# Attention recommender: other places for field copies, DNN products, row transposes and key copies, and the 64x64 tiles on the second layer

### What does this kernel compute?

```python
ids = x + OFFSETS                       # (2048, 24) into a table of 24000 x 128
e = emb_table[ids]
att = e
for l in range(3):
    Q, K, V = (att @ W[l] for W in (Wq, Wk, Wv))     # split into 2 heads of 64
    probs = softmax(einsum('bfhd,bghd->bhfg', Q, K))
    att = einsum('bhfg,bghd->bfhd', probs, V).reshape(B, F, E) + att
att_out = att.reshape(B, F * E) @ final_w
h = relu(e.reshape(B, F * E) @ W1 + b1)
h = relu(h @ W2 + b2)
return sigmoid(att_out + sigmoid(h @ W3 + b3))
```

### What was edited?

`HALVES` goes from layer 0 to layer 1: this layer's probabilities lie in two blocks of 64 rows instead of four of 32 in a 128-row block, and its `out_product` uses 64x64 tiles; layer 0's uses 128x64. The DNN products of a group move from `k == 5` to `k == 0` of the next round, between the residual products and the marks; their copy moves with them. The row transposes move ahead of the first keys product. On ACT the copy of the residual products stays in its place and the copy of the marks goes behind the exponentials; the field copies, both ahead of the exponentials of steps 1 and 4, go one each to the ends of steps 1 and 2 (4 and 5); the first keys copy goes ahead of the exponentials in steps 1 and 4, and behind the row copies in steps 0 and 3. `PAGE_FILL`, a number of empty semaphore instructions at the start of PE's program, goes from 96 to 61.

```diff
--- before.py
+++ after.py
@@ -58,8 +58,8 @@
 
 
 
-    HALVES = (0,)
-    PAGE_FILL = 96
+    HALVES = (1,)
+    PAGE_FILL = 61
 
     x_rows = x.rearrange("b f -> (b f)").rearrange("(c n p) -> n c p", c=NG // P, p=P)
     w1_v = W1.rearrange("(f e) h -> e f h", f=F)
@@ -249,6 +249,10 @@
         def next_step(i, k):
             return (i, k + 1) if k + 1 < NP else (i + 1, 0)
 
+        def dnn_there(i):
+
+            return not isinstance(i, int) or 1 <= i <= NI
+
         def turns(i, k):
 
             return [] if k % L or isinstance(i, int) and i >= NI else [NSET // 2 * (k // L) + s for s in range(2)]
@@ -345,12 +349,11 @@
                 if earlier:
                     pe.wait_ge(att_done[at(earlier[1])[0]], count(*earlier))
 
-                if k % L == 1:
-                    i0, k0 = back(i, k + 2, 0)
-                    if turns(i0, k0):
-                        pe.wait_ge(e_copied, i0 * NSET + turns(i0, k0)[-1] + 1)
-                    if there(i0, k0):
-                        pe.wait_ge(marks_copied, count(i0, k0) * 2)
+                i0, k0 = back(i, k + (2 if k % L == 1 else 1), 0)
+                if turns(i0, k0):
+                    pe.wait_ge(e_copied, i0 * NSET + turns(i0, k0)[-1] + 1)
+                if there(i0, k0):
+                    pe.wait_ge(marks_copied, count(i0, k0) * 2)
                 pe.sem_inc(out_free, 1)
                 for jt in range(JT):
                     if lay in HALVES:
@@ -384,13 +387,11 @@
                         inputs[lay][:, p, m, :], keys[:, :, m, :], start=True, stop=True)
                 last.then_inc(scores_done[lay], 1)
 
-            def mark_products(i, k):
+            def residual_products(i, k):
 
                 lay, p = at(k)
                 i1, k1 = back(i - 1, k + 1, 0)
                 pe.wait_ge(att_done[LASTL - 1], count(i1, k1))
-                earlier = full_before(i, k)
-                pe.wait_ge(values_copied[at(earlier[1])[0]], count(*earlier) * 2)
                 done = full_before(*back(i, k, 2))
                 pe.wait_ge(att_done[at(done[1])[0]], count(*done))
                 by_quad = inputs[lay][:, p, :, 0:F].rearrange("p (j q) f -> p q j f", q=QB)
@@ -400,6 +401,16 @@
                             residual_ps[q * Q:(q + 1) * Q, c, :], mark_w[:, H, :],
                             by_quad[:, q, c * (JT // 2):(c + 1) * (JT // 2), :], start=True, stop=True)
                 last.then_inc(marks_done, 1)
+
+            def mark_products(i, k):
+
+                lay, p = at(k)
+                if k == 0 and dnn_there(i):
+                    pe.wait_ge(dnn_copied, i)
+                else:
+                    earlier = full_before(i, k)
+                    pe.wait_ge(values_copied[at(earlier[1])[0]], count(*earlier) * 2)
+                by_quad = inputs[lay][:, p, :, 0:F].rearrange("p (j q) f -> p q j f", q=QB)
                 for h in range(H):
                     for q in range(QB):
                         last = nc.tensor.matmul(
@@ -408,8 +419,9 @@
                 last.then_inc(marks_done, 1)
 
             def dnn_product(i):
-                pe.wait_ge(fields_done, i * NSET + NSET)
-                earlier = full_before(i, NP - 1)
+
+                pe.wait_ge(fields_done, i * NSET)
+                earlier = full_before(i, 0)
                 pe.wait_ge(values_copied[at(earlier[1])[0]], count(*earlier) * 2)
                 for m in range(FM):
                     for q in range(QB):
@@ -431,13 +443,11 @@
                 lay, p = at(k)
                 if part:
                     pe.wait_ge(values_copied[lay], count(i, k) * 2 - 1)
-                elif k == NP - 1:
-                    pe.wait_ge(dnn_copied, i + 1)
-                elif k % L == 1:
-                    i0, k0 = back(i, k, 1)
-                    if there(i0, k0):
-                        pe.wait_ge(marks_copied, count(i0, k0) * 2)
+                elif k % L == 1 and there(*back(i, k, 1)):
+                    pe.wait_ge(marks_copied, count(*back(i, k, 1)) * 2)
                 else:
+                    if k == 1 and dnn_there(i):
+                        pe.wait_ge(dnn_copied, i)
                     earlier = full_before(i, k)
                     if earlier:
                         pe.wait_ge(values_copied[at(earlier[1])[0]], count(*earlier) * 2)
@@ -470,17 +480,18 @@
                 if there(i1, k1):
                     scores(i1, k1)
                 if lay == LASTL and there(i, k):
+                    residual_products(i, k)
+                if k == 0 and dnn_there(i):
+                    dnn_product(i)
+                if lay == LASTL and there(i, k):
                     mark_products(i, k)
-                if k == NP - 1 and there(i, k):
-                    dnn_product(i)
+                if turns(i, k):
+                    turn_rows(i, k)
                 if k % L == 2 and there(i3, k3):
                     out_product(i3, k3)
                 if there(i, k):
                     pe.wait_ge(low_done[lay], count(i, k))
                     keys_product(i, k, 0)
-                if turns(i, k):
-                    turn_rows(i, k)
-                if there(i, k):
                     if lay != LASTL:
                         values_product(i, k, 0)
                     keys_product(i, k, 1)
@@ -629,13 +640,15 @@
                         act.wait_ge(probs_turned[at(k2)[0]], count(i2, k2))
                 nc.scalar.activation(probs[:, k % 2, 0:G, 0:F], centred[:], ACT.Exp).then_inc(exp_done[lay], 1)
 
-            def copy_marks(i, k):
+            def copy_residual(i, k):
                 i3, k3 = back(i, k, L)
                 act.wait_ge(marks_done, count(i, k) * 2 - 1)
                 if there(i3, k3):
                     act.wait_ge(marked_done, count(i3, k3))
                 nc.scalar.copy(marks[:, G:GM, :].rearrange("p (c j) f -> p c (j f)", c=2),
                                residual_ps).then_inc(marks_copied, 1)
+
+            def copy_marks(i, k):
                 act.wait_ge(marks_done, count(i, k) * 2)
                 nc.scalar.copy(marks[:, 0:G, :].rearrange("p g f -> p (g f)"), marks_ps).then_inc(marks_copied, 1)
 
@@ -648,24 +661,28 @@
                 if there(i2, k2):
                     high_part(i2, k2)
                 if lay == LASTL and there(i, k):
-                    copy_marks(i, k)
-                if k == NP - 1 and there(i, k):
-                    act.wait_ge(dnn_done, i + 1)
-                    nc.scalar.copy(h1_part[:, bass.ds(i * GS, GS)], dnn_ps).then_inc(dnn_copied, 1)
-                if turns(*back(i, k, 1)):
-                    i0, k0 = back(i, k, 1)
-                    for s in turns(i0, k0):
-                        copy_fields(i0, s)
+                    copy_residual(i, k)
+                if k == 0 and dnn_there(i):
+                    act.wait_ge(dnn_done, i)
+                    nc.scalar.copy(h1_part[:, bass.ds(i * GS - GS, GS)], dnn_ps).then_inc(dnn_copied, 1)
+
+                if k % L == 1 and there(i, k):
+                    copy_keys(i, k, 0)
                 if there(i1, k1):
                     exponentials(i1, k1)
-                if there(i, k):
-                    copy_keys(i, k, 0)
+                if lay == LASTL and there(i, k):
+                    copy_marks(i, k)
                 for n, s in enumerate(turns(i, k)):
                     copy_rows(i, s, n)
                 if there(i, k):
+                    if k % L != 1:
+                        copy_keys(i, k, 0)
                     if lay != LASTL:
                         copy_values(i, k, 0)
                     copy_keys(i, k, 1)
+
+                if k % L and turns(i, k - k % L):
+                    copy_fields(i, turns(i, k - k % L)[k % L - 1])
 
             for lay in range(L):
                 act.wait_ge(w_turned, lay + 1)
```

### Where does the old version spend its time?

How to read it: one execution, slowest core, us unless ns; L and a number is a source line. 1 busy time by engine, 2 the same in 40 slices (tenths; PEclk the granted TensorE clock), 3 DMA queues, 4 the chain that set the end, 5 groups by cost and what they waited for, 6 DMA issues and landing times.

```text
span 1256.9 us, 62260 instructions
## 1 busy us (share of the span) xinstructions
PE 1179.4 (94%) x26847; PEld 1063.1 (85%) x26847; DVE 894.5 (71%) x1629; ACT 890.6 (71%) x1459; POOL 396.6 (32%) x424
## 2 busy tenths in 40 slices
PE   3689999999999999999999999999999999999986
PEld 2588888888888888888888888888888888888974
DVE  2357777777777777777777777777777777777863
ACT  2467777777777777777777777777777777777753
POOL 4623323322332332333243233323323323332000
PEclk9799999999999999999999999999999999999997
DMA  2211211211121121122112112111211211221110
GB/s 65 58 43 53 60 43 49 56 46 50 50 54 42 50 56 44 51 54 52 44 50 56 41 51 56 50 47 50 54 42 50 58 44 49 54 50 46 25 28 10
DMA packets 42685, 60.64 MB, mean 48 GB/s; under 512 B 18432, under 2 KB 20120, under 8 KB 42652
## 3 DMA queue, kind: packets, MB, share of 16 engines
q1 hardware_dynamic: 30364, 34.96, 11.3%
q0 software_dynamic: 12288, 25.19, 7.5%
HBM read 26.53 MB, written 0.01 MB: 21 GB/s over the span
## 4 chain that ended last, share of the span: by engine, by line
PE 80%; DVE 7%; ACT 6%; issue 4%; DMA 1%; SPq 0%; POOL 0%; ACTq 0%; DVEq 0%; POOLq 0%
PE keys_ps L425 25%; PE values_ps L445 15%; PE scores_ps L381 15%; PE out_ps L367 8%; PE out_ps L360 6%; ACT keys L618 3%; PE out_ps L460 3%; PE values_ps L405 3%; DVE row_max L712 3%; DVE centred L717 3%; ACT values L594 2%; PE out_ps L399 2%; PE values_ps L417 2%; DMA blocks<-probsT 1%; SPq L291 0%
## 5 line engine op out<-in xcount | busy, mean ns | idle before, releaser
L322 POOL DMA_INDIRECT rows<-in_L_rec_emb_table_dram,ids_now x384 | 387.3, 1009 | 688.9 <-PE out_ps L460 589.2
L618 ACT COPY keys<-keys_ps 128x768 f32<-128x768 f32 x384 | 306.8, 799 | 146.2 <-PE keys_ps L425 137.7
L445 PE MATMUL values_ps<-wv_sb,input 128*128 128x128 f32 x2048 | 277.5, 279 | 18.5 <-ACT values L594 18.3
L445 PEld LDWEIGHTS values_ps<-wv_sb,input 128*128 128x128 f32 x2048 | 262.1, 192 | 37.4 <-ACT values L594 36.8
L712 DVE TENSOR_REDUCE row_max<-scores_ps 128x16 f32<-128x384 f32 x192 | 106.7, 556 | 206.7 <-PE scores_ps L381 206.7
L425 PE MATMUL keys_ps<-high,mT_high 128*128 128x384 f32 x768 | 235.5, 388 | 13.8 <-DVE low L742 13.8
L425 PE MATMUL keys_ps<-low,mT_high 128*128 128x384 f32 x768 | 198.1, 340 | 0.1
L425 PE MATMUL keys_ps<-high,mT_low 128*128 128x384 f32 x768 | 198.0, 339 | 0.0
L742 DVE TENSOR_TENSOR low<-input,high 128x768 fp32r<-128x768 f32 x192 | 178.5, 930 | 6.0 <-ACT high L585 6.0
L594 ACT COPY values<-values_ps 128x512 f32<-128x512 f32 x256 | 150.5, 588 | 44.9 <-PE values_ps L445 33.1
L630 ACT ACTIVATE probs<-centred 128x384 f32<-128x384 f32 x192 | 101.0, 526 | 106.4 <-DVE centred L717 102.4
(11 more groups left out here) (91 smaller groups left out, 1081.9 us busy)
## 6 DMA issues: line engine op xcount, KB each, us to landing
blocks<-probsT SPq DMA_DIRECT2D x512, 64.0 KB, 2.0
rows<-in_L_rec_emb_table_dram,ids_now POOLq DMA_INDIRECT x384, 2.5
w_sb<-in_L_rec_W_dram SPq DMA_DIRECT2D x1, 384.0 KB
x_int<-in_r_x_dram SPq DMA_DIRECT2D x1, 192.0 KB, 2.5
wq_sb<-in_L_rec_Wq_dram SPq DMA_DIRECT2D x1, 192.0 KB
wk_sb<-in_L_rec_Wk_dram SPq DMA_DIRECT2D x1, 192.0 KB
wv_sb<-in_L_rec_Wv_dram SPq DMA_DIRECT2D x1, 192.0 KB
cst<-consts_dram SPq DMA_DIRECT2D x1, 145.5 KB, 3.0
```

Of the source, the lines that this page charges most:

```text
L322: nc.gpsimd.indirect_dma_start(out=rows[:, s * GPS + k, :], out_offset=None, in_=emb_table, in_offset=bass.IndirectOffsetOnAxis(ap=ids_now ...
L445: last = nc.tensor.matmul(values_ps[:, (jt % TV) * E:(jt % TV + 1) * E], inputs[lay][:, p, jt * QB:(jt + 1) * QB, :].rearrange("p b f -> p ...
L618: nc.scalar.copy(keys[:, h, :, :].rearrange("p b f -> p (b f)").rearrange("p (c n) -> p c n", c=2), keys_ps[:, h, :, 0:HALF]).then_inc(key ...
```

### What were the times without the change?

| | |
|---|---|
| median of 3 runs | 1257.03 us (1255.36 to 1261.22) |
| the profiled execution, its span | 1258.75 us, 1256.9 us |
| PE / DVE / ACT / POOL busy | 94% / 71% / 71% / 32% |
| chain that ended last | PE 80%, DVE 7%, ACT 6%, issue 4% |
| copy of values, ACT L594, 128x512 | 588 ns |
| exponentials, ACT L630, 128x384 | 526 ns |
| copy of the residual products, ACT L637, 128x192 | 0.32 us |
| DNN products, PE L417, 48 of a group, in the chain | 0.83 us |
| out_product L367 (128x64) and L360 (64x64), in the chain | 1.54 us, 1.08 to 1.15 us |

### What happened to the run time?

New time over old: 1.040, so slower.

The changed kernel takes 1308.6 us (median of 4 runs, 1305.5 to 1311.4) against 1257.85 us, a ratio of 1.040 (95% interval 1.037 to 1.044). That is 51 us more, and above the forecast range of 1257 to 1286 us.

A forecast was written before the change was run, and what follows sets the result against it. PE was taken to bound the steady state. From 1257 us, 16 us gained and 36 us of new waits (1.15 us a round, 31 rounds) gave 1277 us; the likeliest time was put at 1273 us, range 1257 to 1286.

The forecast's parts named there:

- the tiles changing places: 64x64 and 128x64 out_product tiles swapping layers: counted as nothing, since each layer has as many pages.
- the fill: PAGE_FILL at the start of PE's program: its change was counted as nothing.
- The keys copied ahead of the exponentials: First keys copy on ACT: gains 0.25 of PE's 0.35 us values wait, about 16 us in 62 half rounds.
- The DNN products and the marks one behind the other: At k = 0 the marks wait for the DNN copy, itself behind the residual copy: some 0.6 us added.
- The row transposes wait 0.55 us for the residual copy: Where there is no DNN, the transposes after the marks wait for the late residual copy: some 0.55 us added.

### Why was the prediction wrong?

The prediction forecast slower, which came true, but by 16 us (20 by its sum) instead of 51, and for reasons that are not the main one.

The main cause: the change puts the 64 short 64x64 products of layer 1 directly ahead of the 64 short scores products, at the time when GpSimd issues row gathers. PE then waits inside the scores for nothing that the profile names. They take 1.16 and 2.35 us in the two halves of a round instead of 0.82 and 0.82, 1.88 us a round, 58 us in 31 rounds; the other pieces of a round nearly cancel, and some 7 us come back ahead of and behind the rounds. With the tiles put back on layer 0 and the loop kept at its place, the changed kernel took as long as the one before (ratio 1.0006). With the tiles kept and the gathers of all groups but the first replaced by GpSimd memsets, so that all groups work on the first one's rows, it took 1255.8 us and the scores were at 0.82 us. With only the tiles moved, in the kernel before, the scores took 1.17 and 1.16 us and the kernel 1284.2 us. So the gathers are needed (without them the scores behind the 64x64 tiles are at 0.82 us), and the 64x64 tiles make the stretch regular: with the gathers and the order of the changed kernel but without these tiles the scores take 0.84 and 1.06 us, 0.26 us a round more than before, with two rounds at 1.8 us. The half with 2.35 us needs the new order as well.

That fewer instructions reach PE than it can run would fit this: the gaps begin only after the 17th to 36th of the scores products (after the 49th or later behind the 128x64 tiles), and the first keys product (6 slow products) put between the two runs brings the scores to 0.90 and 1.05 us. But no row shows PE's instruction supply, and gathers that hold up the reading of PE's operands would fit as well. So what lies beneath stays open. The runs tell neither gather traffic from the gather instruction, nor why one half has 2.35 and the other 1.16 us; what the trace shows to differ between the halves is that two block copies are issued 0.10 and 0.72 us into the scores of the slow one, and block copies issued so late without gathers left them at 0.82 us.

- "I count nothing for the tiles changing places, since each layer has as many pages": this is the step that failed. The products do take the same time, 1.08 and 1.47 us in both kernels. What changed is what stands behind them. Before, the short 64x64 products were followed by slow keys products (6 in 1.15 us), and the scores came behind 32 products of 46 ns each.
- "Nothing for the fill": its size was nearly right, but by luck. `PAGE_FILL` went down with the tile move and left PE's loop at the same place modulo 256. The same tile moves without that took 1354 and 1390 us, with 144 and 153 instruction loads instead of 27. And 35 fewer empty instructions start PE's first product at 10.3 us instead of 15.6; with the fill back at 96 the changed kernel took 1311.5 us in one run, against 1308.6 (1305.5 to 1311.4).
- The keys copied ahead of the exponentials take the wait for the values away: right, and worth more. The second keys product of steps 1 and 4 came down by 0.95 us a round, 29 us, where 16 were forecast.
- The DNN products and the marks one behind the other cost a round trip of about 0.6 us at k = 0: right, with +0.50 us for the whole step and the DNN products; PE's wait for the DNN copy is 0.42 us.
- The row transposes wait 0.55 us for the residual copy at k = 3: more than was measured, +0.25 us for the whole step. The residual products up to the marks grew by 0.26 us (the weight loads of the marks wait 0.28 us for the values copy) and the marks up to the transposes by 0.16, and 0.16 us came back since the two keys products are no longer parted by the transposes (1.15 + 0.57 + 1.33 before, 0.63 + 2.26 after).
- Not seen: the scores of steps 2 and 5 take 0.29 us more a round, up to the out_product, for which the change adds two semaphore waits. With the tiles alone moved it was not there, with the tiles alone put back it was; the two waits were not tried by themselves, so their part is not shown.

The forecast terms by themselves (the keys copies, the DNN round trip, the transposes) were summed to +20 us and measured as -0.20 us a round, -6 us. With the tiles put back on layer 0 the kernel took about as long as before, since +9 us for the scores of steps 2 and 5 and +8 us for the other scores were balanced by these 6 us and by about 7.6 us ahead of and behind the rounds.

The timeline of the changed kernel shows three of these points: the DNN products, their copy and the marks that wait for it; the second values product without a wait (against 0.35 us before); and at k = 3 the marks, the residual copy and the transposes that start 0.05 us after it.

```profile
...
705.99 0.88 PE L429 MATMUL values_ps<-e_fields,w_sb 128*32 128x64 f32 x48
...
707.03 0.21 ACT L667 COPY h_part<-values_ps 128x64 f32 x1 [0.23 <-PE values_ps L429]
...
707.29 0.86 PE L416 MATMUL values_ps<-input,mark_w 128*32 128x192 f32 x16 [0.42 <-ACT h_part L667]
...
716.33 1.16 PE L455 MATMUL values_ps<-wv_sb,input 128*128 128x128 f32 x8
...
725.38 0.86 PE L416 MATMUL values_ps<-input,mark_w 128*32 128x192 f32 x16
...
725.94 0.34 ACT L648 COPY marks<-out_ps 128x192 f32<-128x192 f32 x1
...
726.33 0.87 PE L470 MATMUL out_ps<-cst,rows 128*128 128x128 f32 x6
...
```

### What carries over to other kernels?

A run of short TensorE products has a price that depends on what stands next to it: look at the product right behind the one that is moved, and at the DMA issues at that moment, not only at its own duration. Where a wait in such a run is put down to "issue", compare start-to-start times of the whole run; here the waits showed 14 us of 58. When an edit changes how many instructions lie ahead of a large loop, compare the number of instruction loads in the profile first (the queue marked "instruction"); otherwise the experiment measures the shift.

### What did the runs show of the hardware?

- In the changed kernel PE's instructions were loaded in packets of 16 KB (27 packets, 0.44 MB), one every 4 to 14 us from 30 to 156 us, and then none until 1247 us, in nearly all of the loop. In the two runs that moved only the tiles, which puts the loop's start 128 instructions off, there were 117 and 126 more. The same two kernels with 32 short products ahead of the loop, which put it back to the same place modulo 256, are 92 and 106 us faster (1354.3 to 1262.2, 1389.7 to 1284.2). The loss is more than the waits: a burst of nine loads came each time with a stretch of 6.8 us or more with a granted clock of 0.50 (1.2 instead of 2.4 GHz). In the first of the two runs PE's waits before the scores come to 65.8 us, and 13 such stretches at half the clock cost at most 46 us more (an estimate, half of their 92 us). The Trainium skill, "Runtime: NRT & Kernel Launch", section "Instruction fetch mechanics", gives PE an instruction memory of 128 KiB that is refilled in blocks of 16 KiB, 256 instructions; the size of the trace's packets agrees with the 16 KiB.
- The trace has 1,715 PE records in a round of the loop; the count of the program gives 1,739 instructions. By the figures of that page this is 6.7 to 6.8 of 8 blocks (an estimate), and the place of its start decides whether it touches 7 or 8. Whether that is what decides over the reloads is not shown: a shift by 35 instructions brought none (27 loads), one by 128 did. The same section warns that a taken branch out of a window of two pages forces a fetch. This loop jumps back over more than six blocks each round, 28 times, without a load; here the measurement decides.
- Gathers and PE go slower where they meet. In the kernel before, the gather whose issue spanned the end of the 128x64 products and the start of the scores took 1.31 us instead of 0.94, and the scores 0.82. In the changed kernel the gather stayed at 0.95 and the scores took 2.32 us. With only the tiles moved both were longer, 1.29 and 1.18 us.
- The Trainium skill, "TensorEngine Tiling (Array Packing)", section "Key Properties", says that a change of tiling mode drains TensorE. In the run without gathers the scores behind the 64x64 tiles took 0.82 us, as behind the 128x64 tiles before: between these two shapes the runs show no difference.
